# VectorE's scan operations in another order, and new slot tables, in a language-model tower on eight cores

**Trace summary.** One profiled execution on the slowest core, in us unless ns is written; L12 is line 12 of the kernel. 1 busy time (PEld: TensorE's weight loads), 2 busy tenths in 40 slices (PEclk: granted clock), 3 DMA queues, 4 the chain that ended last, 5 costly groups with the idle time before them and its releaser, 6 DMA issues.

```text
span 791.7 us, 15428 instructions; the slowest of 8 cores (784.3 to 791.7 us)
## 1 busy us (share of the span) xinstructions
PE 669.4 (85%) x5059; PEld 365.7 (46%) x5138; DVE 620.4 (78%) x1323; ACT 502.5 (63%) x833; POOL 482.8 (61%) x682
## 2 busy tenths in 40 slices
PE   1718876897988898998998998998989898879998
PEld 0513422353644554544554554554554454435477
DVE  2147788998788988898879988888889987887851
ACT  1335865586765878477756877577757867555732
POOL 3156487757766586657856586647856585555520
PEclk9867988899999999999999999999999999999999
DMA  6254025401243025401243125402242124300000
GB/s 165 71 128 84 13 65 98 63 1 37 72 73 62 1 61 102 67 12 50 71 66 53 31 56 85 69 1 61 65 67 45 31 74 72 59 2 1 1 14 14
DMA packets 62335, 42.83 MB, mean 54 GB/s; under 512 B 25904, under 2 KB 57888, under 8 KB 60920
## 3 DMA queue, kind: packets, MB, share of 16 engines
q1 hardware_dynamic: 58528, 36.54, 24.3%
q10 hardware_dynamic: 3216, 4.79, 2.2%
q0 software_dynamic: 512, 0.53, 0.3%
HBM read 22.37 MB, written 19.40 MB: 53 GB/s over the span
## 4 chain that ended last, share of the span: by engine, by line
PE 48%; DVE 20%; issue 6%; ACT 4%; POOL 3%; SPq 1%; DVEq 0%; another core or an unknown queue 0%; DMA 0%; POOLq 0%
PE Y L1495 8%; PE DT L1475 8%; PE BA L1424 7%; DVE HR L1199 6%; PE U L1455 6%; DVE V L1192 6%; DVE HR L1204 6%; PE BA L1397 3%; POOL V L703 2%; PE FB L1397 2%; DVE CV L1105 2%; ACT HH L765 2%; PE FB L1302 1%; ACT L760 1%; PE BA L1398 1%
## 5 line engine op out<-in xcount | busy, mean ns | idle before, releaser
L703 POOL TENSOR_TENSOR V<-AR,HR 128x256 f32<-128x256 f32 x510 | 365.7, 738 | 214.5 <-DVE HR L1199 173.8
L765 ACT ACTIVATE DT<-DT,ACOL 128x512 f32<-128x512 f32 x255 | 168.9, 662 | 175.7 <-PE DT L1475 117.6
L1199 DVE TENSOR_TENSOR HR<-V,U 128x256 f32<-128x256 f32 x512 | 193.2, 415 | 61.4 <-PE U L1455 34.3
L1192 DVE TENSOR_TENSOR V<-DT,HR 128x512 f32<-128x512 f32 x255 | 175.7, 689 | 26.5 <-ACT DT L765 9.4
L1475 PE MATMUL DT<-DTR,SEL 128*128 128x512 bf16 x431 | 157.0, 399 | 45.9 <-DVE V L1192 33.4
L765 ACT ACTIVATE AR<-DT,ACOL 128x512 f32<-128x512 f32 x255 | 173.8, 682 | 6.9 <-PE DT L1475 5.2
L1204 DVE TENSOR_TENSOR HR<-V,U 128x512 f32<-128x512 f32 x256 | 174.1, 680 | 0.0
L1495 PE MATMUL Y<-HR,CS 128*32 128x256 f32 x2048 | 153.4, 396 | 0.0
L1455 PE MATMUL U<-RM,LS 18*128 18x256 bf16 x1024 | 102.4, 278 | 25.2 <-DVE HR L1204 24.0
L1475 PEld LDWEIGHTS DT<-DTR,SEL 128*128 128x128 bf16 x510 | 41.7, 96 | 133.1 <-issue 62.3
L1455 PEld LDWEIGHTS U<-RM,LS 18*128 18x128 bf16 x1024 | 29.2, 93 | 130.9 <-DVE HR L1204 82.5
(11 more groups left out here) (143 smaller groups left out, 731.8 us busy)
## 6 DMA issues: line engine op xcount, KB each, us to landing
RM<-rows_x SPq DMA_DIRECT2D x60, 144.0 KB
LS<-rows_b SPq DMA_DIRECT2D x60, 72.0 KB
rows_x<-HI SPq DMA_DIRECT2D x16, 192.0 KB, 2.4
rows_x<-MID SPq DMA_DIRECT2D x16, 192.0 KB, 2.3
rows_x<-LO SPq DMA_DIRECT2D x16, 192.0 KB, 2.4
DTR<-rows_x SPq DMA_DIRECT2D x90, 32.0 KB, 6.6
W<-in_w ACTq DMA_DIRECT2D x2, 1024.0 KB, 7.7
rows_b<-HI SPq DMA_DIRECT2D x16, 96.0 KB, 2.3
```

The source lines that it names most:

```text
L703: tt(V[:, 0, cols], AR[:, T % A_RING, cols], HR[:, (t - 1) % H_RING, 0, cols], ALU.mult).then_inc(v_pool_done, 1)
L765: return nc.scalar.activation(dst, src, func, **kw)
L1192: tt(V[:, 1], decay(T), HR[:, (t - 1) % H_RING, 1], ALU.mult).then_inc(v_done, 1)
L1199: tt(HR[:, t % H_RING, 0, cols], V[:, 0, cols], u_bank(T, 0)[:, cols], ALU.add).then_inc(h_pool_done if g == 0 else h_done, 1)
```

**Timings so far.**

| | before |
|---|---|
| time, median of 3 runs | 793.33 us (792.78 to 794.02) |
| span of the profiled execution, slowest core | 791.7 us |
| spans of the eight cores | 784.3 to 791.7 us |
| PE / DVE / ACT / POOL busy | 669.4 / 620.4 / 502.5 / 482.8 us |
| chain that ended last | PE 48%, DVE 20%, issue 6%, ACT 4%, POOL 3% |

**Reference program.**

```python
def step(h, inp):
    dt_t, xc_t, B_t, C_t = inp
    A_bar = jnp.exp(A * dt_t[..., None])
    h = A_bar * h + xc_t[..., None] * B_t[:, None, :]
    y_t = jnp.einsum('bdn,bn->bd', h, C_t) + xc_t * Dp
    return (h, y_t)
```

**Patch.** VectorE's order within one step was: product of half 1, first quarter sum, second quarter sum, half sum. It becomes: product, first quarter sum, half sum, second quarter sum. The semaphore `h_done`, which the half sum and the second quarter sum both raise, now counts the half sum first. GpSimd's second product therefore waits for the whole step before it, and VectorE's product only for the half sum. Where TensorE waited for a whole step it waits for the same count, written otherwise. Besides, nearly every slot table and lead has new values; the core of the diff shows those of the scan and some of the others.

```diff
-SP_LATE = {"hi": 12, "mid": 12, "lo": 23, "hi_dt": 25, "mid_dt": 26, "lo_dt": 29, "rows0": 31, "decay0": 31,
-           "decay1": 31}
-SP_NEXT = {"rows1": 2}
+SP_LATE = {"hi": 13, "mid": 18, "lo": 19, "hi_dt": 19, "mid_dt": 20, "lo_dt": 22, "rows0": 24, "decay0": 30,
+           "decay1": 30}
+SP_NEXT = {"rows1": 10}
...
-ACT_LATE = {"xnT": 0, "xm": 7, "cv0": 7, "silu": 8, "dtx": 9, "na": 9, "e": 10, "bc": 11, "xt": 11, "hi_xb": 12,
-            "ln": 14, "mid_xb": 16, "hi_dt": 19, "mid_dt": 21}
+ACT_LATE = {"xnT": 0, "xm": 4, "cv0": 7, "silu": 8, "dtx": 9, "na": 9, "e": 10, "bc": 11, "xt": 12, "hi_xb": 15,
+            "ln": 16, "mid_xb": 18, "hi_dt": 21, "mid_dt": 22}
...
-DVE_LATE = {"carry": 3, "cv1": 8, "cv2": 8, "cv3": 8, "wl": 17, "dt": 19}
+DVE_LATE = {"carry": 0, "cv1": 8, "cv2": 8, "cv3": 8, "wl": 17, "dt": 19}
...
-DVE_HALF = {"gate": 18, "h1": 25, "hn": 30, "sm": 31}
+DVE_HALF = {"gate": 19, "h1": 25, "hn": 29, "sm": 30}
...
-PE_HALF = {"yT": 20, "wo": 24, "hnT": 29, "s": 30}
+PE_HALF = {"yT": 23, "wo": 24, "hnT": 28, "s": 29}
...
-PE_DT0 = [6, 6, 6, 6, 6, 6, 6, 6, 6, 6, 6, 6, 6, 6, 6, 6, 6, 6, 6, 6, 6, 6, 6, 6, 6, 6, 6, 6, 6, 6, 6, 6]
-
-PE_DT1 = [4, 4, 4, 4, 4, 4, 4, 4, 4, 4, 4, 4, 4, 4, 4, 4, 4, 4, 4, 4, 4, 4, 4, 4, 4, 4, 4, 4, 4, 4, 4, 4]
-
-PE_Y = [-3, -2, -3, -3, -3, -1, -4, -2, -1, -3, -1, -1, -1, -1, -1, -1, -5, -3, -5, -3, -2, -5, -5, -4, -2, -3, -6,
-        -4, -5, -5, -3, -2]
-
-ACT_A0 = [5, 5, 5, 5, 5, 5, 5, 5, 5, 5, 5, 5, 5, 5, 5, 5, 5, 5, 5, 5, 5, 5, 5, 5, 5, 5, 5, 5, 5, 5, 5, 5]
-
-ACT_A1 = [3, 3, 3, 3, 3, 3, 3, 3, 3, 3, 3, 3, 3, 3, 3, 3, 3, 3, 3, 3, 3, 3, 3, 3, 3, 3, 3, 3, 3, 3, 3, 3]
+PE_DT0 = [6, 5, 5, 6, 6, 6, 6, 6, 6, 6, 6, 6, 6, 6, 6, 6, 6, 6, 5, 6, 6, 5, 6, 6, 6, 6, 6, 7, 6, 6, 6, 6]
+
+PE_DT1 = [5, 4, 4, 4, 4, 4, 4, 4, 4, 4, 4, 4, 4, 4, 4, 4, 4, 4, 4, 4, 4, 4, 4, 4, 4, 4, 5, 5, 5, 4, 4, 4]
+
+PE_Y = [-3, -3, -1, -3, -3, -1, -4, -2, 0, -1, -3, -1, -1, -1, -1, -2, -6, -4, -5, -3, -1, -5, -5, -3, -1, -2, -4,
+        -2, -5, -4, -4, -2]
+
+ACT_A0 = [4, 3, 4, 3, 4, 5, 5, 5, 3, 4, 4, 4, 4, 4, 4, 4, 2, 3, 4, 4, 5, 3, 2, 3, 4, 4, 4, 4, 5, 4, 5, 5]
+
+ACT_A1 = [1, 2, 2, 2, 3, 3, 3, 3, 2, 3, 2, 3, 2, 2, 3, 1, 1, 2, 2, 3, 3, 0, 1, 2, 3, 3, 3, 1, 3, 2, 4, 2]
...
+        def second_half_done(T):
+
+            return H_CREDIT + HALVES * T + 1
+
+        def step_done(T):
+
+            return H_CREDIT + HALVES * (T + 1)
...
                     if g == 0:
                         pool.wait_ge(h_pool_done, T)
                     else:
-                        pool.wait_ge(h_done, H_CREDIT + HALVES * (T - 1) + 1)
+                        pool.wait_ge(h_done, step_done(T - 1))
...
+            def add_pool_half(T, g):
+
+                cols = slice(g * D, (g + 1) * D)
+                if T:
+                    dve.wait_ge(v_pool_done, pool_part(T, g))
+                tt(HR[:, T % H_RING, 0, cols], V[:, 0, cols], u_bank(T, 0)[:, cols],
+                   ALU.add).then_inc(h_pool_done if g == 0 else h_done, 1)
+
             def scan_step(m, t):
                 T = m * TU + t
                 if T:
                     dve.wait_ge(a_ready[1], T)
-                    dve.wait_ge(h_done, H_CREDIT + HALVES * T)
+                    dve.wait_ge(h_done, second_half_done(T - 1))
                     tt(V[:, 1], decay(T), HR[:, (t - 1) % H_RING, 1], ALU.mult).then_inc(v_done, 1)
                 dve.wait_ge(y_done, T + 1)
                 dve.wait_ge(u_ready, HALVES * T + 1)
-                for g in range(PH):
-                    if T:
-                        dve.wait_ge(v_pool_done, pool_part(T, g))
-                    cols = slice(g * D, (g + 1) * D)
-                    tt(HR[:, t % H_RING, 0, cols], V[:, 0, cols], u_bank(T, 0)[:, cols],
-                       ALU.add).then_inc(h_pool_done if g == 0 else h_done, 1)
+                add_pool_half(T, 0)
                 if T:
                     dve.wait_ge(v_done, T)
                 dve.wait_ge(u_ready, HALVES * T + 2)
                 tt(HR[:, t % H_RING, 1], V[:, 1], u_bank(T, 1)[:, :], ALU.add).then_inc(h_done, 1)
+                add_pool_half(T, 1)
```

More of the change, by code:

```diff
@@ L73 @@
 }
-SP_LATE = {"hi": 12, "mid": 12, "lo": 23, "hi_dt": 25, "mid_dt": 26, "lo_dt": 29, "rows0": 31, "decay0": 31,
-           "decay1": 31}
-SP_NEXT = {"rows1": 2}
-POOL_EARLY = {"gather": 2, "rs1": 27, "hres0": 29, "hres1": 29, "rs2": 30}
-POOL_LATE = {"w": 13, "r1_xb0": 14, "r1_xb1": 17, "cl0": 17, "cl1": 19, "lo_xb0": 20, "lo_xb1": 20, "r1_dt": 21,
-             "lo_dt": 24}
-POOL_BACK = {"rs": 10, "permute": 12}
-POOL_FILL = {"cs1": 3, "cs2": 16, "cs3": 24, "cs0": 27}
-POOL_HALF = {"rs": 28}
@@ L90 @@
-ACT_EARLY = {"embT": 20, "h0": 24}
-ACT_LATE = {"xnT": 0, "xm": 7, "cv0": 7, "silu": 8, "dtx": 9, "na": 9, "e": 10, "bc": 11, "xt": 11, "hi_xb": 12,
-            "ln": 14, "mid_xb": 16, "hi_dt": 19, "mid_dt": 21}
-ACT_BACK = {"store": 0, "yT": 6, "hnT": 15, "hid0": 17, "hid1": 17, "hid2": 18, "hid3": 18, "hid4": 20, "hid5": 22,
+SP_LATE = {"hi": 13, "mid": 18, "lo": 19, "hi_dt": 19, "mid_dt": 20, "lo_dt": 22, "rows0": 24, "decay0": 30,
+           "decay1": 30}
+SP_NEXT = {"rows1": 10}
+POOL_EARLY = {"gather": 1, "rs1": 26, "hres0": 28, "hres1": 28, "rs2": 29}
@@ new lines @@
+POOL_LATE = {"w": 14, "r1_xb0": 16, "r1_xb1": 17, "cl0": 18, "cl1": 19, "lo_xb0": 20, "lo_xb1": 21, "r1_dt": 22,
+             "lo_dt": 24}
+POOL_BACK = {"rs": 11, "permute": 12}
+POOL_FILL = {"cs1": 4, "cs2": 12, "cs3": 24, "cs0": 31}
+POOL_HALF = {"rs": 26}
+ACT_EARLY = {"embT": 19, "h0": 24}
+ACT_LATE = {"xnT": 0, "xm": 4, "cv0": 7, "silu": 8, "dtx": 9, "na": 9, "e": 10, "bc": 11, "xt": 12, "hi_xb": 15,
+            "ln": 16, "mid_xb": 18, "hi_dt": 21, "mid_dt": 22}
+ACT_BACK = {"store": 5, "yT": 5, "hnT": 14, "hid0": 17, "hid1": 17, "hid2": 17, "hid3": 18, "hid4": 20, "hid5": 21,
@@ L94 @@
             "hid6": 22, "hid7": 23, "gelu": 25}
-ACT_HALF = {"yT": 21, "hnT": 31}
-DVE_EARLY = {"st1": 25, "xa": 26, "st2": 29, "xn": 30}
-DVE_LATE = {"carry": 3, "cv1": 8, "cv2": 8, "cv3": 8, "wl": 17, "dt": 19}
+ACT_HALF = {"yT": 24, "hnT": 29}
+DVE_EARLY = {"st1": 25, "xa": 26, "st2": 28, "xn": 30}
+DVE_LATE = {"carry": 0, "cv1": 8, "cv2": 8, "cv3": 8, "wl": 17, "dt": 19}
 DVE_BACK = {"gate": 1, "h1": 9, "hn": 11, "columns": 15, "sm": 16, "qm": 28, "out": 31}
-DVE_HALF = {"gate": 18, "h1": 25, "hn": 30, "sm": 31}
@@ L100 @@
-PE_EARLY = {"embT": 13, "h0": 23, "xnT": 30}
-PE_LATE = {"xm0": 0, "xm1": 2, "z0": 6, "z1": 7, "dt0": 8, "dt1": 8, "bt": 9, "bc": 9, "xt": 10}
-PE_BACK = {"yT": 4, "wo0": 7, "wo1": 7, "hnT": 12, "s": 15, "hid0": 16, "hid1": 16, "hid2": 17, "hid3": 17,
+DVE_HALF = {"gate": 19, "h1": 25, "hn": 29, "sm": 30}
+PE_EARLY = {"embT": 13, "h0": 23, "xnT": 31}
+PE_LATE = {"xm0": 0, "xm1": 3, "z0": 6, "z1": 7, "dt0": 8, "dt1": 8, "bt": 9, "bc": 10, "xt": 10}
+PE_BACK = {"yT": 4, "wo0": 7, "wo1": 7, "hnT": 12, "s": 15, "hid0": 16, "hid1": 16, "hid2": 16, "hid3": 17,
@@ L1449, in scan_u @@
                     pe.wait_ge(rl_loaded[t // Q], rl_count(m))
-                pe.wait_ge(h_done, HALVES * (T + 1))
+                pe.wait_ge(h_done, step_done(T - 1))
                 for g in range(PH):
@@ L1478, in scan_y @@
             def scan_y(m, t):
-                pe.wait_ge(h_done, H_CREDIT + HALVES * (m * TU + t + 1))
+                pe.wait_ge(h_done, step_done(m * TU + t))
                 if t == 0 and m:
```

**After the run.** Faster: a run takes 2.5% less time than it did.

| | before | after |
|---|---|---|
| median time | 793.67 us (792.78 to 796.11) | 774.18 us |
| ratio to before | 1 | 0.9752 (95%: 0.9729 to 0.9774) |
| span of the profiled execution, slowest core | 791.7 us | 772.4 us |
| spans of the eight cores | 784.3 to 791.7 us | 768.0 to 772.4 us |
| PE / DVE / ACT / POOL busy | 669.4 / 620.4 / 502.5 / 482.8 us | 685.2 / 612.8 / 502.0 / 493.2 us |

The kernel is 2.5% faster, by 19.5 us. One further run of after, at 826.62 us, had four cores of one die at a granted clock of 0.84 to 0.85; it is left out of the ratio (without it the median is 774.1 us), and such runs are left out of the ratios and medians of the experiments too. The busy time of PE isn't comparable: before has records of 431 of the 510 DT matmuls, after has all 510.

What follows compares the result with a forecast made beforehand. The prediction took the scan's steps to be bound by a loop of VectorE's sums and TensorE's U matmuls, no engine being saturated. It summed 793.3 - 7 (GpSimd) - 2 (freed product, decay matmuls) + 3 (tables) to about 788 us, range 774 to 803.

Steps and rivals of the forecast that it cites:

- the strongest way to the other side: In the scan, late decays add some 0.08 us to each of 255 half products, 20 us against 9 gained; slower: 32%.
- what the freed product is worth: On VectorE, most of the 14.0 us idle ahead of the product returns as waits for U; with TensorE's decays, minus 2 us.
- what TensorE's matmuls for the decays might give back: On TensorE, decay matmuls idling 17.5 us behind the half product may give back a few microseconds.
- a wrong loop: VectorE and TensorE in the scan: 1.08 us from last add to first sum plus three sums of 1.43, about 2.5 us.
- The slack of GpSimd's second product: In the scan, product wanted one half sum later; 8.6 us of waits may halve, 4 us in 450, about 7 overall.
- The tables: Background work placed elsewhere in the scan, with shorter leads for ScalarE's decays: plus 3 us.
- The waits that the prediction feared: Half product waiting for ScalarE's late decays, already 3.2 us in 450, as leads shorten and decays queue behind other work.

**Why the prediction was wrong, and where it was right.**

The main cause of the 19.5 us is that the half product no longer needs the result of the operation directly ahead of it on VectorE. Where the kernel after was changed only so that the product waits for the last sum again, it took 784.9 us instead of 774.2: 10.7 us. The same freedom is worth 11.3 us with the old tables (791.6 against 780.3). The tables, the new slots and leads, are the second cause and nearly as large: alone they bring the time from 794.9 to 785.0 us, and on top of the new order some 6 us (780.3 to 774.2, with an uncertainty of about 5).

**Direction and range.** "Faster" was right, and 774.18 lies within 774 to 803 by 0.2 us, and that is luck: 5 us were forecast and 19.5 came. Two slips of arithmetic: the terms add up to 787.3, not 788, and the time named for the strongest way to the other side, 804, lies outside the range.

**The step that failed first: what the freed product is worth.** The prediction held that a product freed from the sum ahead of it would end earlier and then wait for TensorE's input terms U instead, so that most of the gain "should return" ahead of the first quarter sum. Together with what TensorE's matmuls for the decays might give back, it priced what stays at 2 us; 10.7 stayed. The size was read from idle time, 14.0 us in 450 ahead of the product. Idle time counts only the gap after the end of the sum, 0.10 us; not the overlap that is lost as well. Independent neighbours start 0.08 us before the end of the one ahead, so the dependence costs 0.19 us, in 158 of 255 steps. The return was real, but two thirds and not nearly all: 26.7 us won and 17.9 given back as later first sums, by the gaps of the kernel after with and without the wait. With the old tables it was half, 13.9 of 27.6. What TensorE's decay matmuls gave back stays open, as the trace before lacks 79 of their 510 records.

**Behind it, a wrong loop.** The prediction had a bare step bound by U at 2.5 us, with 1.08 us from last sum to first sum. That figure came from a stretch where TensorE started U 0.46 us after the sum, with eight matmuls for the output product, begun 0.57 us earlier, ahead of it. In a row of steps without background work U starts 0.13 us after the sum's end (430.20, 430.33), and the first sum 0.71 after it, no later than the product lets it. Such a step took 2.05 us and was bound by VectorE's own chain. That is less than the 2.20 us to which the prediction added up the four durations, because neighbours overlap. Nor was this rare: in 136 of the 255 steps before, the first sum followed the product at once, starting over 0.06 us before its end. Freeing the product made U the limit more often: such steps are 144 in the kernel after with the wait put back and 109 without it. The quiet step fell to 1.89 us. Taking the step for bound by U at 2.5 us hid what there was to win on VectorE.

The Trainium skill, "Perfetto Trace Analysis", section "DVE / Act Engine Instruction (TENSOR_ADD, Activation, etc)", has the profiled end at the acknowledgement of the write, where the semaphore is raised, while the next instruction may begin its prefetch earlier, when execution ends. The trace agrees: neighbours overlap by 0.08 us, and one that waits for the other's semaphore starts 0.10 after its end.

**The slack of GpSimd's second product, forecast at 7 us.** Wrong in size. With the half sum and the second quarter sum exchanged and nothing else, the kernel took 791.6 us against 794.9, ratio 0.9961 (0.9938 to 0.9984): 3 us. With the new tables the exchange brought nothing (785.0 without, 784.9 with). The prediction hoped to halve 8.6 us of waits for GpSimd between 240 and 690 us, but only 2.0 of them stood ahead of the second quarter sum, the one that moved; they vanished. The other 6.6 stood ahead of the first, and there the waits were 8.1 us with the sums exchanged.

**The tables, forecast at plus 3 us.** Wrong in sign: the tables took 6 to 10 us off. The waits that the prediction feared did grow: those of the product for ScalarE's decays from 9.4 us in the scan to 16.3. But the shorter leads aren't shown to be their cause, as with the old, longer leads put back they were 18.1 us, and the time rose. What the prediction didn't look for were waits that the old slots made by themselves. VectorE stood 8.9 us in six waits for RS, the scale of a normalisation, whose slot on GpSimd was one scan step later than that of its reader on VectorE. Putting only this slot back cost 4.6 us (778.8). Putting only the lists of leads back cost 8.8 (783.0); which waits carry that is shown only in part, the waits for TensorE's output product Y being 13.4 us there against 0.4.

**What to carry to other kernels.**

In a chain on one in-order engine, put an independent operation between each result and its reader: here a quarter sum moved behind the half sum takes off 0.19 us wherever the product follows directly, 158 of 255 steps, with no work saved. Measure such a cost from start to start, since idle time leaves out the overlap that a dependence takes away. And find the bound of a loop in several quiet steps in a row, not in one step from a busy stretch; then price what takes over once that bound is moved, which here gave back a half to two thirds.

**What the runs showed that was not expected.**

The Trainium skill, "VectorE: DVE Perf Modes", section "The DRAIN you can't avoid", says of a chain of eight copies that a semaphore after each cost nothing. Here the wait for a direct neighbour's semaphore isn't free: with it the product follows at +0.104 us, without it at -0.083, and the kernel is 10.7 us longer. Read onto this kernel, that statement would have made the wait put back free; the measurement decides. The page's chain is one of copies; why the two differ stays open.

The gain came at a lower granted clock. The view of the cores before, and then after:

```profile
die 0 (median of its cores): 790.1 us, clock 0.958
die 1 (median of its cores): 786.3 us, clock 0.964
```

```profile
die 0 (median of its cores): 770.1 us, clock 0.943
die 1 (median of its cores): 769.8 us, clock 0.943
```

The new leads go with it: the old order with all new tables had 0.939 to 0.950 on its cores, while the kernel after with the old leads had 0.952 to 0.967. On the slowest cores the largest difference lies between 60 and 150 us, where the clock was 0.83 before and 0.77 after, a mix of the 1.2 and 2.4 GHz levels; ahead of that stretch TensorE had been busy for some 21 of the first 60 us in both. Why the leads would change it stays open.
